# Weighted sums of causal attention taken three and four steps at a time, and ternary weights made in halves, in a one-core transformer layer

### Which function is being tuned?

```python
def _quantize(w):
    gamma = jnp.mean(jnp.abs(w))
    return jnp.clip(jnp.round(w / (gamma + EPS)), -1.0, 1.0)

def _L0_attn_ref(x, Wq, bq, Wk, bk, Wv, bv, Wo, bo):
    q, k, v = (proj(Wq, bq), proj(Wk, bk), proj(Wv, bv))      # 16 heads of 16
    scores = jnp.einsum('bhqd,bhkd->bhqk', q, k) / jnp.sqrt(jnp.float32(HD))
    scores = scores + bias                                    # slope of the head * (key - last key)
    scores = jnp.where(causal, scores, jnp.finfo(scores.dtype).min)
    attn = jax.nn.softmax(scores, axis=-1)
    ctx = jnp.einsum('bhqk,bhkd->bhqd', attn, v)
    return ctx.transpose(0, 2, 1, 3).reshape(b, s, d) @ Wo + bo

def _L0_ffn_ref(x, w1, w2, w3):
    hidden = jax.nn.sigmoid(x @ _quantize(w1).T) * (x @ _quantize(w2).T)
    return hidden @ _quantize(w3).T

x = x + _L0_attn_ref(_layernorm(x), ...)
x = x + _L0_ffn_ref(_layernorm(x), ...)
```

### What was edited?

Five things are changed. Visits are three steps long in the last three units of chunk 2 and four steps long in chunk 3 (two before). `probs` has 12 slots instead of 11, and from the second unit of chunk 2 on seven more slots are taken in the buffers of the projections, `qk_hl`, `wq_s`, `wk_s` and `wv_s`, the first use of them behind the last projection. The ternary weights are made in halves, between the turns of a step instead of behind it. TensorE does 12 transposes ahead of the first scores. What follows from that (which slot an instruction uses, the counts of the semaphores) is adapted.

```diff
--- before.py
+++ after.py
@@ -48,7 +48,8 @@
     R_END = P
     R_MAX = R_END - 2
     SHIFT = -32.0
-    KSLOTS, QSLOTS, PSLOTS, KPOOL = 7, 3, 11, 5
+    KSLOTS, QSLOTS, PSLOTS, KPOOL = 7, 3, 12, 5
+    VISITS_16, WSLOTS = (4, 4, 4, 4), PSLOTS + 7
     SBANKS, RING, SIDE_AFTER = 3, 4, 1
     K_DMAS, Q_DMAS, PART_DMAS, FIRST = 3, 2, 2, 4
 
@@ -80,6 +81,21 @@
 
         v = u - 1
         return first_step[u] - (3 if n_steps[v] > TPC else 2)
+
+    WIDE_FROM = first_step[(NCH - 2) * NHG + 1]
+    visits = {}
+    for u in range(NU):
+        j = 0
+        for n in {4: (2, 2), 8: (2,) * 4, 12: (3,) * 4 if u > (NCH - 2) * NHG else (2,) * 6, 16: VISITS_16}[n_steps[u]]:
+            j += n
+            visits[first_step[u] + j] = n
+
+    slot, slot_user, last_in = [], [], {}
+    for n in range(G * NS):
+        p = n % PSLOTS if n < G * WIDE_FROM else (n - G * WIDE_FROM) % WSLOTS
+        slot.append(p)
+        slot_user.append(last_in.get(p))
+        last_in[p] = n
 
     LOADS_AT, TURNS_AT = [None, 2, 6, 6], 8
 
@@ -174,7 +190,7 @@
     head_groups = head_first + [V01, *XT, K10, Q10]
     head_splits = [g for g in head_first if g[0] in "kq"]
     HEAD_BANKS = [0, 1, 2, 3, 0, 1, 2, 3, 0, 1, 2, 1]
-    WARM_UP = 30
+    WARM_UP, KEEP_WARM = 30, 12
 
 
     post = post_groups(NCH - 1)
@@ -330,6 +346,13 @@
 
         def lo_rows(g):
             return hT_of(g)[:, 1, g[3], :] if g[3] < LAST else hT_of(g)[0:RL, 0, LAST, :]
+
+        def prob(n):
+
+            p = slot[n] - PSLOTS
+            if p < 0:
+                return probs[:, slot[n], :]
+            return qk_hl[:, p // 2, p % 2, :] if p < 4 else (wq_s, wk_s, wv_s)[p - 4].rearrange("p k n -> p (k n)")
 
         def hi_lo(i):
 
@@ -783,7 +806,7 @@
                 u, j = steps[s]
                 n, q0 = G * s + h, diag(u, j)
                 pool.wait_ge(probs_ready, n + 1)
-                block = probs[:, n % PSLOTS, q0:q0 + P]
+                block = prob(n)[:, q0:q0 + P]
                 nc.gpsimd.affine_select(out=block, in_=block, compare_op=ALU.is_ge, fill=0.0, base=0,
                                         pattern=[[1, P]], channel_multiplier=-1).then_inc(causal_ok, 1)
 
@@ -904,9 +927,13 @@
                 n = G * s + h
                 q0 = diag(u, j)
                 act.wait_ge(scores_ready, n + 1)
-                if n >= PSLOTS:
-                    act.wait_ge(pv_done, n - PSLOTS + 1)
-                nc.scalar.activation(probs[:, n % PSLOTS, q0:CH], pS[:, n % SBANKS, q0:CH], ACT.Exp)\
+                if slot_user[n] is not None:
+                    act.wait_ge(pv_done, slot_user[n] + 1)
+                if n == G * WIDE_FROM + PSLOTS:
+                    need_side(act, ("v", NCH - 1, 1))
+                    for i in range(2):
+                        act.wait_ge(parts_out[i], PART_DMAS * 16 * (len(splits) // 2))
+                nc.scalar.activation(prob(n)[:, q0:CH], pS[:, n % SBANKS, q0:CH], ACT.Exp)\
                     .then_inc(probs_ready, 1)
 
             def save_ctx(u):
@@ -1003,7 +1030,7 @@
                 elif kind == "w":
                     wb = w.bitcast(BF16)
                     if g[1] == 0 or g[1] == 1:
-                        pe.wait_ge(tern_ok, 3)
+                        pe.wait_ge(tern_ok, 6)
                         for t, r in enumerate(FROWS):
                             ins = pe.transpose(wb[:, t * P:t * P + r], tern_v[g[1]][0:r, t, g[2] * P:(g[2] + 1) * P],
                                                identb[0:r, 0:r])
@@ -1105,7 +1132,7 @@
                     else:
                         pe.wait_ge(probs_ready, G * s + h + 1)
                     pe.matmul(pO[32 * h:32 * h + VW, q0:CH], vals[:, j, units[u][1] * G + h, :],
-                              probs[:, (G * s + h) % PSLOTS, q0:CH], start=j == 0, stop=j == n_steps[u] - 1)\
+                              prob(G * s + h)[:, q0:CH], start=j == 0, stop=j == n_steps[u] - 1)\
                         .then_inc(pv_done, 1)
 
             pe.wait_ge(ident_ok, 1)
@@ -1130,19 +1157,21 @@
                     for g in head_groups:
                         if in_s_bank[number[g]] > 0:
                             need_empty(pe, g)
+                    for _ in range(KEEP_WARM):
+                        pe.transpose(pS[:, SBANKS - 1, 0:P], ident[:, :], ident[:, :])
                 for h in range(G):
                     scores(s, h)
                     for use in turns_after(s, h) if h >= early else ():
                         max_turn(*use)
                     if h == SIDE_AFTER and side[s]:
                         side_group(side[s])
-                    if h == 2 and s and s % 2 == 0:
-                        weighted(s - 2)
-                        weighted(s - 1)
+                    if h == 2 and s in visits:
+                        for v in range(s - visits[s], s):
+                            weighted(v)
                     if swap_after(s, h):
                         swap_max(swap_after(s, h))
-            weighted(NS - 2)
-            weighted(NS - 1)
+            for v in range(NS - visits[NS], NS):
+                weighted(v)
             pe.wait_ge(probs_ready, G * NS)
             for g in tail_groups:
                 side_group(g)
@@ -1294,6 +1323,21 @@
                     dve.wait_ge(m_in, 16 * u)
                 nc.vector.tensor_copy(mT[:, :], max_bank(x)[0:2 * G * TPC, 0:P]).then_inc(mT_ok, 1)
 
+            def ternary(n, half):
+
+                n, second = divmod(n, 2)
+                i = (2, 0, 1)[n]
+                t = (FT if i < 2 else KT) // 2
+                dst, src = tern_v[i][:, half * t:(half + 1) * t, :], w_rows[i][:, half * t:(half + 1) * t, :]
+                if not second:
+                    if n == 1:
+                        dve.wait_ge(tern_ok, 2)
+                    nc.vector.tensor_scalar(dst, src, thr[:, 0, i:i + 1], None, ALU.is_gt).then_inc(gt_ok, 1)
+                else:
+                    dve.wait_ge(gt_ok, 2 * n + 2)
+                    nc.vector.scalar_tensor_tensor(out=dst, in0=src, scalar=thr[:, 1, i:i + 1], in1=dst,
+                                                   op0=ALU.is_ge, op1=ALU.add).then_inc(tern_ok, 1)
+
             def invert(c):
                 dve.wait_ge(den_in, 16 * (c + 1))
                 n = den_rows(c)
@@ -1343,6 +1387,8 @@
                         side_op(side[s])
                     if swap_after(s, h):
                         split_max(swap_after(s, h))
+                    if s in TERN_STEPS and h % 2:
+                        ternary(s - TERN_STEPS[0], h // 2)
                     if c >= 1 and ph == POST_AT[c] + 3:
                         if h == 0:
                             rstds += 1
@@ -1363,20 +1409,8 @@
                         ins = scale_row(xin, xin, h)
                         if h == TPC - 1:
                             ins.then_inc(xn_ok, 1)
-                if s in TERN_STEPS:
-                    n, second = divmod(s - TERN_STEPS[0], 2)
-                    i = (2, 0, 1)[n]
-                    if not second:
-                        if n == 1:
-                            dve.wait_ge(tern_ok, 1)
-                        nc.vector.tensor_scalar(tern_v[i], w_rows[i], thr[:, 0, i:i + 1], None, ALU.is_gt)\
-                            .then_inc(gt_ok, 1)
-                    else:
-                        dve.wait_ge(gt_ok, n + 1)
-                        nc.vector.scalar_tensor_tensor(out=tern_v[i], in0=w_rows[i], scalar=thr[:, 1, i:i + 1],
-                                                       in1=tern_v[i], op0=ALU.is_ge, op1=ALU.add).then_inc(tern_ok, 1)
                 if s == TERN_STEPS[-1] + 1:
-                    dve.wait_ge(tern_ok, 3)
+                    dve.wait_ge(tern_ok, 6)
                     nc.vector.memset(vals[:, T // P // 2:T // P, :, HD:VW], 1.0).then_inc(gt_ok, 1)
                 if ph == 5 and c >= 1:
                     invert(c - 1)
```

### What does the profiler show before the change?

One profiled execution on the slowest core, in us unless ns is written; L12 is line 12 of the kernel. 1 busy time (PEld: TensorE's weight loads), 2 busy tenths in 40 slices (PEclk: granted clock), 3 DMA queues, 4 the chain that ended last, 5 costly groups with the idle time before them and its releaser, 6 DMA issues.

```text
span 633.6 us, 10789 instructions
## 1 busy us (share of the span) xinstructions
PE 594.6 (94%) x3440; PEld 367.3 (58%) x3440; DVE 463.4 (73%) x1197; ACT 364.3 (58%) x777; POOL 185.9 (29%) x394
## 2 busy tenths in 40 slices
PE   7888789999999999999999999999999999999887
PEld 5555446565657655555556665555555555556377
DVE  5966988677878876578787788788888888511077
ACT  3446447655654446567575465576676665786521
POOL 7645622261442241340213422203200400432500
PEclk9979888999999999999999999999999999999999
DMA  6894743642313106432140031173231210011000
GB/s 193 268 275 124 220 120 86 202 143 78 86 36 102 36 26 198 148 82 75 37 119 25 12 102 35 52 199 93 62 93 35 80 43 1 2 44 44 1 18 33
DMA packets 27452, 57.50 MB, mean 91 GB/s; under 512 B 5316, under 2 KB 14916, under 8 KB 23940
## 3 DMA queue, kind: packets, MB, share of 16 engines
q1 hardware_dynamic: 27396, 56.82, 31.5%
HBM read 40.69 MB, written 14.80 MB: 88 GB/s over the span
## 4 chain that ended last, share of the span: by engine, by line
PE 74%; DVE 14%; issue 5%; ACT 4%; DMA 1%; POOL 1%; ACTq 0%; POOLq 0%
PE pO L1107 19%; PE pS L1094 19%; PE pM L1073 16%; PE pM L1048 5%; DVE pm L1273 5%; PE pM L985 3%; PE pM L1056 2%; DVE pM L1276 2%; ACT probs L909 2%; PE pM L1034 2%; PE pM L993 2%; DMA qst<-mT 1%; PE pS L985 1%; PE pS L1048 1%; DVE work L1241 1%
## 5 line engine op out<-in xcount | busy, mean ns | idle before, releaser
L909 ACT ACTIVATE probs<-pS 128x512 f32<-128x512 f32 (+3 forms) x640 | 300.6, 546 | 171.8 <-PE pS L1094 169.4
L1273 DVE TENSOR_REDUCE pm<-pM 128x1 f32<-128x512 f32 x384 | 239.3, 682 | 43.2 <-PE pM L1073 42.4
L1094 PE MATMUL pS<-qst,kst 128*128 128x512 f32 (+3 forms) x640 | 247.1, 406 | 8.4 <-ACT probs L909 4.2
L1073 PE MATMUL pM<-kst,qst 126*128 126x512 f32 (+3 forms) x640 | 229.2, 387 | 10.5 <-DVE pm L1276 4.1
L1094 PEld LDWEIGHTS pS<-qst,kst 128*128 128x128 f32 x640 | 120.0, 192 | 95.7 <-issue 49.1
L1073 PEld LDWEIGHTS pM<-kst,qst 126*128 126x128 f32 x640 | 121.0, 192 | 51.2 <-DVE pm L1273 14.5
L1276 DVE CUSTOM_DVE_ANT_0 pM<-pM,mask 128x128 f32<-128x128 f32 (+3 forms) x256 | 119.8, 523 | 39.3 <-PE pM L1073 38.8
L787 POOL TENSOR_SCALAR_AFFINE_SELECT probs<-probs 128x128 f32<-128x128 f32 x256 | 77.3, 314 | 220.7 <-ACT probs L909 213.1
L1107 PE MATMUL pO<-probs,vals 128*17 128x512 f32 (+3 forms) x1280 | 135.3, 537 | 0.0
L1107 PEld LDWEIGHTS pO<-probs,vals 128*17 128x17 f32 x1280 | 30.3, 97 | 66.0 <-issue 41.1
L1048 PE MATMUL pM<-x2T,wT 128*128 128x256 f32 x268 | 40.2, 292 | 3.5 <-DVE x2T L1233 2.0
(11 more groups left out here) (146 smaller groups left out, 381.0 us busy)
## 6 DMA issues: line engine op xcount, KB each, us to landing
kst<-parts SPq DMA_DIRECT2D x78, 256.0 KB
qst<-parts SPq DMA_DIRECT2D x30, 256.0 KB, 4.0
parts<-qk_hl SPq DMA_DIRECT2D x28, 256.0 KB, 4.2
ctx_dram<-ctx_raw SPq DMA_DIRECT2D x15, 256.0 KB, 3.6
xin<-in_L_attn_x SPq DMA_DIRECT2D x5, 512.0 KB, 5.0
out<-work SPq DMA_DIRECT2D x8, 256.0 KB, 4.0
work<-ctx_dram SPq DMA_DIRECT2D x7, 256.0 KB
work<-rden_dram SPq DMA_DIRECT2D x7, 256.0 KB
```

The lines of the kernel that those rows point to most:

```text
L909: nc.scalar.activation(probs[:, n % PSLOTS, q0:CH], pS[:, n % SBANKS, q0:CH], ACT.Exp)\
L1073: pe.matmul(max_bank(x)[:, 0:N], qst[0:R_MAX, u % QSLOTS, h, t * P:(t + 1) * P], kst[0:R_MAX, n % KSLOTS, h, 0:N], start=True, stop=True). ...
L1094: pe.matmul(pS[:, n % SBANKS, q0:CH], kst[0:R_END, sl, h, b:b + P], qst[0:R_END, u % QSLOTS, h, q0:CH], start=True, stop=True).then_inc(sc ...
L1273: nc.vector.tensor_reduce(dst, bank, AX.X, ALU.max).then_inc(max_free, 1)
```

### What were the times without the change?

| | before |
|---|---|
| median of 3 runs (lowest to highest) | 632.77 us (631.12 to 634.45) |
| the profiled execution, and its span | 635.31 us, 633.6 us |
| TensorE busy in the span (weight loads beside it) | 594.6 us, 94% (367.3 us, 58%) |
| VectorE, ScalarE, GpSimd busy | 463.4, 364.3, 185.9 us (73%, 58%, 29%) |
| chain that ended last | PE 74%, DVE 14%, issue 5%, ACT 4% |
| chunk 2, 230 to 400 us: PE, DVE, ACT busy | 166.00, 130.86, 101.36 of 170 us |
| chunk 3, 400 to 588 us: PE, DVE, ACT busy | 183.25, 129.21, 124.80 of 188 us |
| granted clock of TensorE, 33:36, 36:38, 38:40, 40:42, 42:44 us | 0.78, 0.50, 0.50, 0.62, 1.00 |
| granted clock of TensorE, 70:74, 74:78, 78:82, 82:86 us | 1.00, 0.71, 0.50, 0.94 |

### What did the forecast say?

The prediction took TensorE to bound the kernel where the longer visits act. From 632.8 us it subtracted 4 us for fewer visits (7 less 3 lost) and 2 us for the start and the ternary halves: 626.8 us, range 621.5 to 632.

### What happened to the run time?

Change in run time: +0.74%.

The changed kernel is slower: 638.81 us in the median of 6 runs (636.71 to 647.48) against 632.68 us (631.12 to 634.45). The ratio is 1.0074, interval 1.0053 to 1.0095; the two runs near 647 us were disturbed and count in the median but not in the ratio, and the median of the other four is 637.49 us. The profiled execution took 638.2 us, its span was 636.5 us, 2.9 us more than before.

What follows compares the result with a forecast made beforehand.

Steps and rivals of the forecast that it cites:

- TensorE bounds the kernel there: Where the longer visits act, in chunk 3: TensorE busy 39.35 of 40 us, so a visit's cost beyond its columns is paid in full.
- A visit costs 0.3 us beyond its columns: Visits on TensorE: 2.03 us each, of which 1024 columns take 1.71 us; about 0.3 us are entering and leaving.
- 22 fewer give 7 us: Chunk 3 goes from 32 visits to 16, three units of chunk 2 from 18 to 12; this saves 7 us.
- I take 3 us off for starved engines and the exposed end: Chunks 2 and 3: four-step visits starve VectorE and ScalarE, the last unit's last visit is exposed; 4 us of gain remain.
- 0.15 us per long visit: Chunk 3: assumed cost of VectorE's and ScalarE's starvation in each of the 16 long visits.
- strongest counter-case: Chunk 3: starvation costs 0.8 us in each of 16 long visits, gain gone, 635 us; no chance of its own given.
- The first four scores at half speed: Start: TensorE idles 1.41 us, then four scores take 2.33 us; transposes in the gap hold the clock, gaining 1 to 2 us.
- the ternary halves: Ternary weights made in halves shorten a 2.45 us wait of TensorE by about 1 us; VectorE's work there stays.
- the wait at 76.78 us: A 2.45 us wait behind a ternary operation, the row maxima's negation and a reduction; to shrink by about 1 us.
- a last visit over four steps would be exposed: End of the last unit: its last visit, now over four steps, is exposed; no separate size given, within 3 us of losses.

### Why was the prediction wrong?

It forecast 626.8 us, 4 us gained by fewer visits and 2 in the first 85 us. The kernel took 638.81 us, a ratio of 1.0074 to before. In the traces VectorE can be followed by its reductions, and the units by ScalarE's copy of `pO` at the end of each.

**The main cause.** The visits of four steps in chunk 3 make VectorE, which reduces the raw scores of the next unit to row maxima, the engine that sets the time, and they take away the cover of a transfer. With visits of two put back in chunk 3 alone the kernel took 630.32 us, a ratio of 0.9958 to before; the copies of `pO` in chunk 3 then kept the spacing of before to 0.06 us. TensorE fills four banks for VectorE and cannot go further ahead. When it goes into a visit of 3.56 us, VectorE has 1.9 us of work, and begins again 0.77 us behind the end: it idles for 2.42 us. Sixteen reductions at 0.603 us and that idle time are 12.07 us, and four steps took 12.09, where two visits of two had needed 11.58. TensorE's own work had shrunk as forecast, to 11.30 us: that is what four steps took when VectorE's reductions in chunk 3 were made over 256 of 512 columns, in the changed kernel (628.49 us). Between the two kernels with this edit in both, the three units of chunk 3 that had lost 8.6 us lost 3.4, so VectorE's reductions are 5.1 us of the loss. TensorE waited in small pieces, turns 0.60 us apart instead of 0.47, which its busy share does not show: 12.09 of 12.09 us in those four steps.

**"TensorE bounds the kernel there; of 40 us it is busy for 39.35, VectorE for 33.00."** True, and the wrong thing to conclude from. In two steps of full turns VectorE worked for 4.88 of 5.79 us, with 0.91 idle of which 0.71 could not be used (a visit of 1.84 us, less 1.9, plus 0.77), so the slack was 0.2 us in two steps, not the 17% that the busy share suggests. With half the reductions' columns the kernel before took 626.47 us, 6.3 less: VectorE was already a limit in some stretches, which the share of 83% did not tell either.

**"A visit costs 0.3 us beyond its columns, 22 fewer give 7 us."** The size per visit was right: 0.28 us, by four steps in 11.30 us with one visit, once VectorE was relieved, against 11.58 with two. For 22 visits that is 6.2 us. The Trainium skill, TensorEngine Tiling (Array Packing), Key Properties, says that a change of the tiling mode drains TensorE; a visit goes from products with 128 output rows to four with 17 rows side by side and back, and a cost of 0.28 us agrees with that, though no run here parts the drain from the rest.

**"I take 3 us off for starved engines and the exposed end."** This is the step that failed. The changed kernel is 5.9 us slower than with every visit at two steps (ratios 1.0074 and 0.9981), where the forecast had it 4 us faster; with 6.2 us saved by 22 visits fewer, about 12 us were lost and not 3. The mechanism was named, and its price guessed at 0.15 us per long visit, with 0.8 us as the strongest counter-case. The trace of the kernel before had the price. Its VectorE makes 8 reductions in 4.88 us, works on for 1.71 us into a visit (474.38 to 476.09) and begins again 0.78 us behind its end (476.22 to 477.00). With the 3.7 us that the forecast gave a long visit, the estimate for four steps is 9.76 us of work and 2.77 idle, 12.5 us against TensorE's 11.3. Measured were 12.09 against 11.30, 0.79 us in such a period of full turns. That is the 0.8 of the counter-case, but its time does not follow from it: 16 visits at 0.65 us more than assumed are 10.4 us, so it should have read 637.2 us and not 635. That 637.2 would have come so near (632.8 times the ratio of 1.0074 is 637.5) is partly luck: the four long visits of the last unit, which has no turns, lose nothing to VectorE (the unit took 45.25 us with whole and with halved reductions), and a transfer that the counter-case does not have made up for them. The forecast also put ScalarE beside VectorE as starved. It did not set the period: its 16 exponentials took 8.3 of the 12.09 us (468.67 to 477.00) where VectorE's reductions took 9.65.

**What it left out altogether** is the transfer of the maxima. The maxima of the next unit are transposed and sent to `qst` two steps ahead of the unit's end, and the first scores of the next unit wait for them. The timeline of the transfer before and after, around the end of the second unit of chunk 3 (SP's queue):

```profile
498.94 0.70 SPq L543 DMA_DIRECT2D qst<-mT  x1
```

```profile
497.71 0.69 SPq L566 DMA_DIRECT2D qst<-mT  x1
```

From the issue at 497.71 to the first score at 500.16 are 2.45 us. Before the change a visit (1.70 us from 498.62) and scores of the old unit covered it, and the first score stood at 502.14, 3.2 us behind its issue, with nothing to wait for. Visits at every fourth step leave that place empty: waits of 1.49 and 1.45 us in chunk 3, 1.30 behind the last unit with threes. With the last long visit of each unit of chunk 3 cut into two of two steps the kernel took 635.57 us, the two waits in chunk 3 were gone, and the last four steps of the units took as long as before. They had cost 1.37, 1.29 and 0.94 us; the third had no such wait, and its cause stays open. The Trainium skill, DMA: Bandwidth & Descriptors, Anatomy of one DMA — SWDGE (gpsimd) path, gives a transfer that GpSimd issues a fixed cost of about 2.0 us whatever its size; the 2.45 us here, for a transfer of 16 KB issued by SyncE and up to the start of its consumer, are of that order.

**"The first four scores at half speed, and the ternary halves: together 2 us."** Right for the scores, wrong for the wait at 76.78 us. With every visit at two again the kernel took 632.01 us, a ratio of 0.9981 with an interval from 0.9960 to 1.0002: about 1.2 us in the middle, and neither nothing nor the 2 us can be excluded. The granted clock, by windows of the changed kernel (us, PE busy, clock, DMA, GB/s):

```profile
36.00:38.00 2.00, 1.70 (x7) 1.00 0.93 227
38.00:40.00 2.00, 1.79 (x9) 1.00 0.99 245
...
74.00:78.00 4.00, 2.75 (x14) 0.69 0.93 284
78.00:82.00 4.00, 4.00 (x20) 0.50 0.04 15
```

From 36 to 40 us the clock is 1.00 where it was 0.50 (1.2 GHz): the transposes filled the gap, no idle time came ahead of the scores. TensorE then waits 0.30 us for ScalarE ahead of the fourth score, but a few steps on it is 1.72 us ahead (a turn at 43.51 us, before at 45.23). The first copy of `pO` stands at 54.4 us in five of the kernels with the transposes and at 56.09 and 55.16 in two without; in the changed kernel's own trace it stands at 55.89, for which no cause is shown.

Between the first and the second copy of `pO`, where the halves begin, 0.5 us were gained (14.79 against 15.30 us), and nothing behind it. The wait of 2.45 us shrank to 1.25, but an idle stretch of 1.07 us that was not there before now stands ahead of it:

```profile
73.54 0.70 PE L1100 MATMUL pM<-kst,qst 126*128 126x512 f32 x2 [1.07 <-issue]
...
76.08 0.88 PE L1035 MATMUL pM<-identb,work 128*128 128x128 bf16 x6 [1.25 <-DVE pm L1302]
```

TensorE is 0.70 us ahead of before at 71.71 us, ahead of both, and still 0.70 us at 76.08, behind both. From 78 to 82 us the clock is 0.50 as it was before. The Trainium skill, TensorE: Matmul & The Clock Gate, Part 1, says that the clock of the array is set by how busy it has been recently; both stretches agree, 1.00 where transposes ran ahead of the scores and 0.50 where TensorE had idled twice.

**The end.** The forecast feared that a last visit over four steps would be exposed. The copy of `pO` does wait longer for the last visit, 2.11 us against 1.08, but the last unit as a whole was 0.38 us shorter than before, since it has four visits fewer.

### What carries over to other kernels?

An engine that works ahead through a ring of banks may pause for as long as the ring holds work for its consumer, here 1.9 us, less the 0.77 us that the consumer needs to start again; batches longer than that turn the consumer's spare share into idle time. Here three steps are past that point: 8.83 us by VectorE against an estimate of 8.55 for TensorE alone (5.79 for two steps and 11.30 for four, each with one visit), while for two steps VectorE's 5.59 (4.88 and 0.71) are below 5.79. So set the batch by two periods, worked out from rows: the producer's (work and batch) and the consumer's (its work in the period, the batch, less what the ring holds, plus the restart), and take the longest batch at which the first is still the greater. A batch also moves what lay between two dependent instructions: look for every transfer that the old places had hidden.

### What did the runs show of the hardware?

Two things were not expected. The pace of the turns on TensorE falls from 0.47 to 0.60 us without a wait of note in the list of waits (0.6 us in all for reductions of full banks between 400 and 600 us, 2.0 us for masked ones), so a producer held by a full ring can look busy all the time (12.09 of 12.09 us) where its work needs 11.30. Over the whole unit it was busy for 45.71 of 47.94 us: of 2.52 us lost, 0.93 are hidden in this way and 1.59 show as idle time. And runs of one and the same program part differ in the first 92 us: the third copy of `pO` stood at 91.66 us in the kernel before and at 90.12 us in the kernel that differs from it only later on (half of the reductions' columns in chunk 3), so a gain of a microsecond there can't be read from one pair of traces.

VectorE's reduction of a bank takes 0.69 us over 512 columns and 0.42 over 256, that is 1.05 ns a column and 0.15 us fixed. The Trainium skill, VectorE: DVE Perf Modes, Why PSUM operands drop a tier, holds PSUM operands in fp32 to one element a cycle, and the slope agrees with its 0.96 GHz.
